# Graph attention on one core: the row factor of batches 2 to 7 through memory instead of through TensorE

## The chip, the core and the metric

The kernel runs on one core of a Trainium2 chip. The time is the device time of the whole program in microseconds, from the start of the launch to its end; a profiled execution also has a span, from the first to the last instruction that the profiler records. Five engines work side by side, each through its own list of instructions in order: TensorE (PE), VectorE (DVE), ScalarE (ACT), GpSimd (POOL) and SyncE (SP). They wait for each other at semaphores only.

## What is computed

Eight batches of a graph with 1024 nodes and 128 features:

```python
h = relu(layernorm(x))                       # x: 8 x 1024 x 128
Wh = h @ W.T                                 # 128 -> 128
si, sj = Wh @ a[:128], Wh @ a[128:]
e = leaky_relu(si[:, :, None] + sj[:, None, :], 0.2)
att = softmax(where(adj > 0, e, -9e15), axis=-1)    # adj: 8 x 1024 x 1024
out = x + elu(att @ Wh)
```

## The kernel before

The exponential of a leaky ReLU of a sum is a maximum of two products, so the softmax needs no 1024 x 1024 exponential. With g = exp(0.8 si) for each row and q = exp(-0.8 sj) for each column, the weight of an edge is max(g, q), and what is left over (b = exp(sj - m)) scales the rows of Wh. VectorE makes the weights of one batch in eight steps, one for each source tile jt of 128 nodes: `edge_weights(n, jt)` (L495) reads `g_row` (1024 values of g, the same on all 128 partitions, in PSUM), `q_col` and `edges` (a very large number where there is an edge, 0 where there is none) and writes `weights[:, jt]`. TensorE multiplies each such tile with the scaled Wh (`v`), eight products into the banks `acc` for a source: `sum_source(n, jt)` for jt 0 to 5, and `finish_tiles(n)` for jt 6 and 7, which begins only when all eight weights are made. In the last batch the sums of sources 4 to 7 run target by target (`finish_last_tiles`).

Beside that, each batch is prepared one batch ahead. VectorE normalises `x` into `xn` (`row_statistics`, `normalise`, L464). TensorE turns it (`fill_hT`, L697, into the banks `prep0` and `prep1`), ScalarE applies the ReLU on the way to `hT` (`prepare`, L305 and L310), TensorE multiplies with W and the two vectors (`fill_wh`, the projection, L708, into `prep2`, `prep0`, `prep1`), ScalarE copies the result to `wh` (`drain_wh`, L320) and takes g and q from it (`exp_factors`, L331 and L332; `g_col` is 128 x 8). TensorE spreads g over the partitions with eight transposes of a broadcast column (`fill_g`, L732), which is where `g_row` comes from. `fill_m` (L723, L725) sends the largest sj to all partitions; VectorE reduces it (`score_shift`, L484), and ScalarE's `exp_shifted` (L337) and GpSimd's `scale_rows` (L251) make `v`.

ScalarE also turns the integer adjacency into `edges`, two source tiles at a time (`mark_edges(n, c)`, L343, c from 0 to 3), and does the exponential of the ELU (`exp_of_negative_part`, L348 and L350). After the weights of batch n VectorE does `elu(n - 1)` (L523), and then the weights of batch n + 1, which wait for `g_filled`.

The order on every engine is written out by hand; nothing reorders it. SyncE issues all loads and stores on one queue: for each batch the store of an earlier batch, one load of x (512 KB) and four of the adjacency (`load_adj`, 1 MB each, L198), as `adj_cols` comes free when `mark_edges` has read it. There are eight slots of 1 MB, for two batches.

## Time and profile before

| | us |
|---|---|
| median of 3 runs (lowest, highest) | 164.16 (164.07, 164.45) |
| the profiled execution, its time | 164.22 |
| the profiled execution, its span | 162.4 |
| TensorE busy in the span | 155.1 |
| VectorE busy | 139.6 |
| ScalarE busy | 107.7 |
| GpSimd busy | 60.8 |
| the DMA queue's share of 16 engines' span | 65.3% |

The span lies 1.8 us inside the time of its own execution; sums below are made against that execution. Busy times are sums over one engine; whether an engine sets the end is read from the chain of waits, which goes back from the last instruction to what released it.

### The profile page before, as it was taken

What the parts mean: (1) busy time and instruction counts of PE and PEld (TensorE: products, weight loads), DVE (VectorE), ACT (ScalarE), POOL (GpSimd) and SP (SyncE); (2) the same over time, 40 slices, a digit from 0 to 9 for tenths busy, and PEclk for the clock granted to TensorE, in tenths of its full rate; (3) what the DMA queues carried; (4) which work ended last, traced back from release to release, by engine and by line L of the source; (5) the groups of instructions that cost most, each with busy time, mean ns of one, the idle gap of its engine ahead of it and who ended that gap; (6) DMA issues with size and microseconds to landing.
All of it is one profiled execution on the core that took longest, in us unless ns stands there. A gap on an engine that the chain in (4) does not pass through costs nothing.

```text
span 162.4 us, 3405 instructions
## 1 busy us (share of the span) xinstructions
PE 155.1 (95%) x1357; PEld 153.9 (95%) x1357; DVE 139.6 (86%) x253; ACT 107.7 (66%) x158; POOL 60.8 (37%) x43
## 2 busy tenths in 40 slices
PE   7999999989999999999999999999999999999950
PEld 7989999979999999999999999999999999999950
DVE  1857998999989998899889999899889809899693
ACT  3069949997986499476976499467967778131260
POOL 2442321444172804544261804543261404540520
PEclk9999999999999999999999999999999999999996
DMA  5999999999998997199916996199703000210042
GB/s 158 303 400 429 421 426 415 419 420 418 422 416 335 408 422 309 52 359 416 428 48 200 387 428 278 76 352 424 317 2 129 4 0 0 94 41 0 4 182 85
DMA packets 7794, 42.32 MB, mean 261 GB/s; under 512 B 864, under 2 KB 1504, under 8 KB 3808
## 3 DMA queue, kind: packets, MB, share of 16 engines
q1 hardware_dynamic: 7776, 42.08, 65.3%
q8 instruction: 12, 0.20, 0.5%
q14 instruction: 6, 0.05, 0.1%
HBM read 37.88 MB, written 4.19 MB: 259 GB/s over the span
## 4 chain that ended last, share of the span: by engine, by line
PE 90%; DVE 7%; ACT 1%; issue 0%; DVEq 0%
PE acc L740 65%; PE prep L708 9%; PE g_row L732 4%; PE prep L697 4%; PE acc L780 4%; DVE weights L495 2%; DVE xn L464 1%; PE acc L715 1%; DVE xn L624 1%; PE prep L723 1%; DVE num L604 1%; DVE hT L610 1%; DVE y L617 1%; ACT y L407 1%; PE prep L725 1%; PE prep L740 1%
## 5 line engine op out<-in xcount | busy, mean ns | idle before, releaser
L740 PE MATMUL acc<-v,weights 128*128 128x129 f32 x1008 | 118.2, 275 | 0.0
L740 PEld LDWEIGHTS acc<-v,weights 128*128 128x128 f32 x1008 | 115.2, 192 | 0.3 <-DVE weights L495 0.2
L495 DVE SCALAR_TENSOR_TENSOR weights<-g_row,q_col,edges 128x1024 f32<-128x1024 f32 x63 | 78.1, 1275 | 4.6 <-PE g_row L732 4.1
L343 ACT ACTIVATE edges<-adj_cols 128x2048 bf16<-128x2048 int32 x31 | 58.8, 1908 | 23.8 <-DVE weights L495 23.5
L251 POOL TENSOR_TENSOR v<-wh,b_col 128x1032 f32<-128x1032 f32 (+2 forms) x9 | 15.5, 1721 | 43.3 <-ACT b_col L337 39.6
L257 POOL TENSOR_TENSOR y<-num,rden 128x1024 f32<-128x1024 f32 x7 | 13.3, 1898 | 22.5 <-DVE rden L519 22.5
L263 POOL TENSOR_TENSOR res<-ey,xs 128x1024 f32<-128x1024 f32 x7 | 16.5, 2358 | 13.9 <-DVE ey L523 13.9
L464 DVE SCALAR_TENSOR_TENSOR xn<-xs,stats,rstd 128x128 f32<-128x128 f32 x64 | 19.1, 361 | 0.1
L246 POOL TENSOR_TENSOR rstd<-var,neg_half 128x8 f32<-128x8 f32 (+1 forms) x9 | 13.5, 1505 | 13.5 <-DVE var L453 13.0
L708 PE MATMUL prep<-w_all,hT 128*128 128x130 f32 x128 | 15.9, 276 | 0.0
L708 PEld LDWEIGHTS prep<-w_all,hT 128*128 128x128 f32 x128 | 15.0, 191 | 0.0
L448 DVE BATCH_NORM_STATS2 stats<-xs 128x6 f32<-128x256 f32 x32 | 11.4, 415 | 3.2 <-DMA xs<-in_x 3.1
L305 ACT ACTIVATE hT<-prep 128x512 f32<-128x512 f32 x16 | 9.3, 587 | 6.9 <-PE prep L697 6.9
L348 ACT ACTIVATE ey<-y 128x1024 f32<-128x1024 f32 x7 | 7.3, 1044 | 6.0 <-POOL y L257 6.0
L320 ACT ACTIVATE wh<-prep 128x390 f32<-128x390 f32 (+1 forms) x24 | 9.6, 455 | 2.3 <-PE prep L708 2.3
L513 DVE TENSOR_TENSOR num<-acc,tiny_row 128x387 f32<-128x387 f32 (+1 forms) x21 | 10.0, 509 | 0.1
L697 PE MATMUL prep<-ident,xn 128*128 128x128 f32 x64 | 8.7, 273 | 0.6 <-DVE xn L464 0.6
L523 DVE SCALAR_TENSOR_TENSOR ey<-ey,y 128x1024 f32<-128x1024 f32 x7 | 8.7, 1238 | 0.0
L732 PE MATMUL g_row<-ident,g_col 128*128 128x128 f32 x64 | 8.3, 273 | 0.0
L697 PEld LDWEIGHTS prep<-ident,xn 128*128 128x128 f32 x64 | 7.3, 141 | 0.8 <-DVE xn L464 0.8
L407 ACT ACTIVATE y<-num,rden 128x128 f32<-128x128 f32 x8 | 2.7, 391 | 7.8 <-DVE rden L608 7.8
L780 PE MATMUL acc<-idle 128*128 128x128 f32 x34 | 6.9, 381 | 1.1 <-DVE idle L525 1.1
(59 smaller groups left out, 82.0 us busy)
## 6 DMA issues: line engine op xcount, KB each, us to landing
adj_cols<-in_adj_turned SPq DMA_DIRECT2D x31, 1024.0 KB, 13.6
xs<-in_x SPq DMA_DIRECT2D x7, 512.0 KB, 6.4
out<-res SPq DMA_DIRECT2D x7, 512.0 KB, 3.0
adj_cols<-in_adj_turned SPq DMA_DIRECT2D x2, 512.0 KB, 7.6
xs<-in_x SPq DMA_DIRECT2D x2, 256.0 KB, 3.0
out<-xn SPq DMA_DIRECT2D x2, 192.0 KB, 2.4
w_all<-in_params SPq DMA_DIRECT2D x1, 129.0 KB, 4.0
out<-xn SPq DMA_DIRECT2D x2, 64.0 KB, 1.6
```

What stands on the lines that cost most here:

```text
L246: nc.gpsimd.tensor_tensor(rstd[:, t0:t1], var[:, t0:t1], neg_half[:, t0:t1], ALU.pow).then_inc(rstd_ready, 1)
L251: nc.gpsimd.tensor_tensor(v[:, n % 2, t0:t1], wh[:, n % 2, t0:t1, 2:2 + NW], b_col[:, t0:t1].unsqueeze(2).to_broadcast([P, t1 - t0, NW]), ...
L257: nc.gpsimd.tensor_tensor(tiles(y[:, :]), num[:, :, 0:D], spread(rden[:, :], TILES), ALU.mult).then_inc(y_ready, 1)
L263: nc.gpsimd.tensor_tensor(res[:, :], ey[:, :], xs[:, n], ALU.add).then_inc(res_ready, 1)
L343: nc.scalar.activation(edges[:, 2 * c:2 * c + 2], adj_cols[:, slot], ACT.Relu, scale=LARGE).then_inc(edges_ready, 1)
L464: done = nc.vector.scalar_tensor_tensor(xn[:, t * D:(t + 1) * D], x_of(n, t, t + 1), stats[:, n % 2, t, 1:2], rstd[:, t:t + 1].to_broadcas ...
L495: nc.vector.scalar_tensor_tensor(weights[:, jt], g_row[:, :], q_col[:, n % 2, jt:jt + 1], edges[:, jt], ALU.max, ALU.min).then_inc(weighte ...
L697: last = nc.tensor.transpose(prep[half][:, t * P:(t + 1) * P], xn[:, (half * HT + t) * D:(half * HT + t + 1) * D], ident[:, :])
L708: last = nc.tensor.matmul(bank[:, (t - t0) * UW:(t - t0 + 1) * UW], hT[:, t * P:(t + 1) * P], u[:, :], start=True, stop=True)
L732: last = nc.tensor.transpose(g_row[:, t * P:(t + 1) * P], g_col[:, t:t + 1].to_broadcast([P, P]), ident[:, :])
L740: return nc.tensor.matmul(bank_of(i, n), weights[:, jt, i * P:(i + 1) * P], v[:, n % 2, jt], start=jt == 0 and (i % 3 == 0 or alone), stop ...
L780: last = nc.tensor.matmul(acc[1][:, 0:P], idle[:, :], idle[:, :], start=True, stop=True)
```

## The change

From batch 2 on g is spread over the partitions by two DMAs and a copy. TensorE turns `g_col` with one transpose into 8 x 128 (`turn_factor`), ScalarE copies that to `g_turned` and issues a DMA of 4 KB to memory (`drain_turned`), then waits for it and issues a second DMA that reads the 4 KB row once for each of 128 partitions into `g_wide`, 512 KB in all (`spread_factor`), and when that has landed and the weights of the batch before are made, copies `g_wide` to `g_row` (`copy_factor`). Both DMAs are on ScalarE's own queue. Batches 0 and 1 keep `fill_g`.

```diff
+            def drain_turned(n):
+                act.wait_ge(g_turn_filled, n - SPREAD + 1)
+                wait(act, g_written, 16 * (n - SPREAD))
+                nc.scalar.activation(g_turned[:, :], prep[0][0:TILES, 0:P], ACT.Copy).then_inc(g_turned_ready, 1)
+                act.wait_ge(g_turned_ready, n - SPREAD + 1)
+                act.dma_start(g_rows[n].rearrange("o (t p) -> (o t) p", p=P), g_turned[:, :]).then_inc(g_written, 16)
+
+            def spread_factor(n):
+                act.wait_ge(g_written, 16 * (n - SPREAD + 1))
+                act.wait_ge(g_filled, n)
+                act.dma_start(g_wide[:, :], g_rows[n].to_broadcast([P, N])).then_inc(g_spread, 16)
+
+            def copy_factor(n):
+                act.wait_ge(g_spread, 16 * (n - SPREAD + 1))
+                act.wait_ge(weighted, TILES * n)
+                nc.scalar.activation(g_row[:, :], g_wide[:, :], ACT.Copy).then_inc(g_filled, 1)
...
+            for n in range(1, LAST):
+                prepare(n + 1)
+                for i in range(len(WH_FILLS)):
+                    drain_wh(n + 1, i)
+                exp_factors(n + 1)
+                negative_part(n - 1)
+                drain_turned(n + 1)
+                exp_of_negative_part(n - 1)
+                mark_edges(n + 1, 0)
+                spread_factor(n + 1)
+                exp_shifted(n + 1)
+                drain_sum(n + 1)
+                mark_edges(n + 1, 1)
+                copy_factor(n + 1)
+                mark_edges(n + 1, 2)
+                mark_edges(n + 1, 3)
...
                 edge_weights(n, 4)
+                if n < LAST:
+                    score_maxima(n + 1)
...
                 edge_weights(n, 5)
-                if n < LAST:
-                    score_maxima(n + 1)
...
+            def turn_factor(n):
+                pe.wait_ge(factors_ready, n + 1)
+                pe.wait_ge(drained, DRAINS * (n + 1))
+                nc.tensor.transpose(prep[0][0:TILES, 0:P], g_col[:, :], ident[:, :]).then_inc(g_turn_filled, 1)
...
                 sum_source(n, 0)
-                sum_source(n, 1)
                 for i in range(len(WH_FILLS)):
                     fill_wh(n + 1, i)
+                sum_source(n, 1)
+                turn_factor(n + 1)
                 sum_source(n, 2)
-                sum_source(n, 3)
                 fill_m(n + 1)
-                sum_source(n, 4)
-                sum_source(n, 5)
-                fill_g(n + 1)
+                for jt in range(3, STREAMED):
+                    sum_source(n, jt)
                 finish_tiles(n)
```

TensorE's list in batch 1, from the last products of source 0 on (`acc2`). Before, source 1 (`acc0` to `acc2`) stands ahead of the projection of batch 2 (`prep2`, `prep0`, `prep1`):

```order
L740 MATMUL acc2<-v,weights 128x129
L740 MATMUL acc0<-v,weights 128x129 [waits weighted]
L740 MATMUL acc0<-v,weights 128x129 x2
L740 MATMUL acc1<-v,weights 128x129 x3
L740 MATMUL acc2<-v,weights 128x129 x2
L708 MATMUL prep2<-w_all,hT 128x130 [waits drained,sum_drained]
L708 MATMUL prep2<-w_all,hT 128x130 x2
L708 MATMUL prep0<-w_all,hT 128x130 [waits drained]
L708 MATMUL prep0<-w_all,hT 128x130 x2
```

Now the projection comes straight behind source 0, and the one transpose of `g_col` behind source 1:

```order
L778 MATMUL acc2<-v,weights 128x129
L741 MATMUL prep2<-w_all,hT 128x130 [waits drained,sum_drained]
L741 MATMUL prep2<-w_all,hT 128x130 x2
L741 MATMUL prep0<-w_all,hT 128x130 [waits drained]
L741 MATMUL prep0<-w_all,hT 128x130 x2
L741 MATMUL prep1<-w_all,hT 128x130 [waits drained]
L741 MATMUL prep1<-w_all,hT 128x130
L778 MATMUL acc0<-v,weights 128x129 [waits weighted]
L778 MATMUL acc0<-v,weights 128x129 x2
L778 MATMUL acc1<-v,weights 128x129 x3
L778 MATMUL acc2<-v,weights 128x129 x2
L774 MATMUL prep0<-ident,g_col 8x128 [waits drained,factors_ready]
```

The projection moved up by one source. At the other end of the same batch TensorE's list before is source 5, the eight transposes of `fill_g`, sources 6 and 7 (x15 and the product ahead of it), and the turning of the next batch's `xn`:

```order
L740 MATMUL acc<-v,weights 128x129 [waits weighted]
L740 MATMUL acc<-v,weights 128x129 x7
L732 MATMUL g_row<-ident,g_col 128x128 [waits weighted,factors_ready]
L732 MATMUL g_row<-ident,g_col 128x128 x7
L740 MATMUL acc<-v,weights 128x129 [waits weighted]
L740 MATMUL acc<-v,weights 128x129 x15
L697 MATMUL prep<-ident,xn 128x128 [waits drained,xn_ready]
L697 MATMUL prep<-ident,xn 128x128 x3
```

Now, from source 5 on:

```order
L778 MATMUL acc<-v,weights 128x129 [waits weighted]
L778 MATMUL acc<-v,weights 128x129 x7
L778 MATMUL acc<-v,weights 128x129 [waits weighted]
L778 MATMUL acc<-v,weights 128x129 x15
L730 MATMUL prep<-ident,xn 128x128 [waits g_turned_ready,drained,xn_ready]
L730 MATMUL prep<-ident,xn 128x128 x3
```

The eight transposes and their wait are gone, and the turning waits for `g_turned_ready` too. ScalarE's list before, from the second marking of batch 2 (`adj_loaded5` is a slot of the adjacency) to the first of the next:

```order
L343 ACTIVATE edges<-adj_cols 128x2048 [waits weighted,adj_loaded5]
L320 ACTIVATE wh<-prep2 128x3x130 [waits v_ready,prep_filled]
L320 ACTIVATE wh<-prep0 128x3x130 [waits prep_filled]
L320 ACTIVATE wh<-prep1 128x2x130 [waits prep_filled]
L331 ACTIVATE g_col<-wh 128x8 [waits wh_ready]
L332 ACTIVATE q_col<-wh 128x8
L348 ACTIVATE ey<-y 128x1024 [waits y_ready]
L350 ACTIVATE ey<-ey 128x1024 [waits neg_ready]
L337 ACTIVATE b_col<-wh,minus_m 128x8 [waits m_ready]
L326 ACTIVATE tiny_row<-prep2 128x128 [waits num_copied,m_ready]
L343 ACTIVATE edges<-adj_cols 128x2048 [waits weighted,adj_loaded6]
L343 ACTIVATE edges<-adj_cols 128x2048 [waits weighted,adj_loaded7]
L343 ACTIVATE edges<-adj_cols 128x2048 [waits weighted,adj_loaded0]
```

Now, from the negative part of the ELU on:

```order
L370 ACTIVATE ey<-y 128x1024 [waits y_ready]
L347 ACTIVATE g_turned<-prep0 8x128 [waits g_written,g_turn_filled]
L349 DMA g_rows<-g_turned 8x128 [waits g_turned_ready]
L374 ACTIVATE ey<-ey 128x1024 [waits neg_ready]
L365 ACTIVATE edges<-adj_cols 128x2048 [waits weighted,adj_loaded4]
L354 DMA g_wide<-g_rows 128x1024 [waits g_filled,g_written]
L342 ACTIVATE b_col<-wh,minus_m 128x8 [waits m_ready]
L331 ACTIVATE tiny_row<-prep2 128x128 [waits num_copied,m_ready]
L365 ACTIVATE edges<-adj_cols 128x2048 [waits weighted,adj_loaded5]
L359 ACTIVATE g_row<-g_wide 128x1024 [waits weighted,g_spread]
L365 ACTIVATE edges<-adj_cols 128x2048 [waits weighted,adj_loaded6]
L365 ACTIVATE edges<-adj_cols 128x2048 [waits weighted,adj_loaded7]
```

Two DMA issues, the copy of the 8 x 128 block and the copy to `g_row` have come in, each with its wait, and all four markings of a batch now lie behind its projection, the last two behind the copy to `g_row`.

## Rows read from the trace of the kernel before

**Rows 1.** The page, part 1: busy time, share of the span, instructions of each engine.
```profile
PE 155.1 (95%) x1357; PEld 153.9 (95%) x1357; DVE 139.6 (86%) x253; ACT 107.7 (66%) x158; POOL 60.8 (37%) x43
```
**Rows 2.** Chain that ended last, in order of time: start us, us, what.
```profile
33.84 3.72 PE acc L740 x32
...
83.15 0.87 PE g_row L732 x8
84.03 3.57 PE acc L740 x32
87.60 0.87 PE prep L697 x8
...
92.05 1.79 PE prep L708 x16
...
101.31 0.87 PE g_row L732 x8
```
**Rows 3.** Timeline, DVE, 82 to 103 us: start, us, line, operation, [idle before].
```profile
82.20 1.22 DVE L523 SCALAR_TENSOR_TENSOR ey<-ey,y 128x1024 f32<-128x1024 f32 x1
84.06 2.48 DVE L495 SCALAR_TENSOR_TENSOR weights<-g_row,q_col,edges 128x1024 f32<-128x1024 f32 x2 [0.64 <-PE g_row L732]
...
97.78 0.29 DVE L484 TENSOR_REDUCE minus_m<-prep 128x1 f32<-128x128 f32 x1 [0.64 <-PE prep L725]
...
100.37 1.22 DVE L523 SCALAR_TENSOR_TENSOR ey<-ey,y 128x1024 f32<-128x1024 f32 x1
102.23 2.48 DVE L495 SCALAR_TENSOR_TENSOR weights<-g_row,q_col,edges 128x1024 f32<-128x1024 f32 x2 [0.64 <-PE g_row L732]
```
**Rows 4.** Groups by line and form, ACT: busy us, mean ns, idle before.
```profile
L343 ACT ACTIVATE edges<-adj_cols 128x2048 bf16<-128x2048 int32 x31 | 58.8, 1908 | 23.8 <-DVE weights L495 23.5 <-DMA adj_cols<-in_adj_turned 0.2
...
L305 ACT ACTIVATE hT<-prep 128x512 f32<-128x512 f32 x16 | 9.3, 587 | 6.9 <-PE prep L697 6.9
...
L350 ACT ACTIVATE ey<-ey 128x1024 f32<-128x1024 f32 x7 | 7.4, 1058 | 0.2
L348 ACT ACTIVATE ey<-y 128x1024 f32<-128x1024 f32 x7 | 7.3, 1044 | 6.0 <-POOL y L257 6.0
```
**Rows 5.** Timeline, ACT, batch 1.
```profile
30.26 5.51 ACT L343 ACTIVATE edges<-adj_cols 128x2048 bf16<-128x2048 int32 x3
```
**Rows 6.** Timeline, DVE, the step from batch 1 to batch 2.
```profile
45.88 1.36 DVE L523 SCALAR_TENSOR_TENSOR ey<-ey,y 128x1024 f32<-128x1024 f32 x1
47.74 2.48 DVE L495 SCALAR_TENSOR_TENSOR weights<-g_row,q_col,edges 128x1024 f32<-128x1024 f32 x2 [0.49 <-PE g_row L732]
```
**Rows 7.** The page, part 6: DMA issues, count, KB each, us to landing.
```profile
out<-res SPq DMA_DIRECT2D x7, 512.0 KB, 3.0
...
out<-xn SPq DMA_DIRECT2D x2, 64.0 KB, 1.6
```
**Rows 8.** The load of x issued at 86.3 us, 0.4 us behind a 512 KB store.
```profile
L193 SPq DMA_DIRECT2D xs<-in_x x1: 433/433/433, 86.3 to 86.3; - x1
...
DMA to landing us min/median/max: 4.5/4.5/4.5
```
**Rows 9.** The fourth adjacency load of batch 3, issued at 34.0 us (duration of issue, ns).
```profile
L198 SPq DMA_DIRECT2D adj_cols<-in_adj_turned x1: 327/327/327, 34.0 to 34.0; - x1
...
DMA to landing us min/median/max: 18.1/18.1/18.1
```
**Rows 10.** The store issued at 49.7 us on the same queue.
```profile
DMA to landing us min/median/max: 3.8/3.8/3.8
```
**Rows 11.** Windows of 2 us: busy of PE, PEld, DVE, ACT, POOL, clock, DMA share, GB/s.
```profile
98.00:100.00 2.00, 2.00 (x20) 2.00 (x19) 2.00 (x3) 1.90 (x3) 1.51 (x1) 1.00 0.96 401
100.00:102.00 2.00, 2.00 (x20) 2.00 (x20) 1.58 (x2) 1.83 (x2) 0.74 (x2) 1.00 0.13 53
```
**Rows 12.** Timeline, DVE, the last batch.
```profile
138.55 2.48 DVE L495 SCALAR_TENSOR_TENSOR weights<-g_row,q_col,edges 128x1024 f32<-128x1024 f32 x2 [0.57 <-PE g_row L732]
...
142.72 7.20 DVE L495 SCALAR_TENSOR_TENSOR weights<-g_row,q_col,edges 128x1024 f32<-128x1024 f32 x6
```

More of the change, by code:

```diff
@@ L12, with graph_attention_kernel @@
 AX = mybir.AxisListType
-def graph_attention_kernel(nc, x, adj, adj_turned, params, out):
+def graph_attention_kernel(nc, x, adj, adj_turned, params, g_rows, out):
     BATCHES, P, TILES, D = x.shape
@@ L37, in graph_attention_kernel @@
     LAST = BATCHES - 1
+    SPREAD = 2
     STREAMED = TILES - 2
@@ L71, in graph_attention_kernel @@
         g_col = sb("g_col", [P, TILES])
+        g_wide = sb("g_wide", [P, N])
+        g_turned = sb("g_turned", [TILES, P])
         tiny_row = sb("tiny_row", [P, 2, NW])
@@ L106, in graph_attention_kernel @@
         g_filled, v_ready = sem("g_filled"), sem("v_ready")
+        g_written, g_spread = sem("g_written"), sem("g_spread")
+        g_turn_filled, g_turned_ready = sem("g_turn_filled"), sem("g_turned_ready")
         g_head_filled, head_weighted = sem("g_head_filled"), sem("head_weighted")
@@ L344, in mark_edges, with negative_part, exp_of_negative_part @@
                                      scale=LARGE).then_inc(edges_ready, 1)
-            def exp_of_negative_part(n):
+            def negative_part(n):
                 act.wait_ge(y_ready, n + 1)
                 nc.scalar.activation(ey[:, :], y[:, :], ACT.Relu, scale=-1.0).then_inc(neg_ready, 1)
+            def exp_of_negative_part(n):
                 act.wait_ge(neg_ready, n + 1)
@@ L385, in _ @@
             exp_factors(1)
-            for n in range(BATCHES):
-                if n < LAST:
-                    mark_edges(n + 1, 0)
-                    if n > 0:
-                        prepare(n + 1)
-                    mark_edges(n + 1, 1)
-                    if n > 0:
-                        for i in range(len(WH_FILLS)):
-                            drain_wh(n + 1, i)
-                        exp_factors(n + 1)
-                if n > 0:
-                    exp_of_negative_part(n - 1)
-                if n < LAST:
-                    exp_shifted(n + 1)
-                    drain_sum(n + 1)
-                    mark_edges(n + 1, 2)
-                    mark_edges(n + 1, 3)
+            mark_edges(1, 0)
+            mark_edges(1, 1)
+            exp_shifted(1)
+            drain_sum(1)
+            mark_edges(1, 2)
+            mark_edges(1, 3)
+            for n in range(1, LAST):
[14 more added lines that the diff above has]
+                mark_edges(n + 1, 3)
+            negative_part(LAST - 1)
+            exp_of_negative_part(LAST - 1)
             for k, (t0, t1) in enumerate(LAST_GROUPS):
@@ L583, in _ @@
                 edge_weights(n, 5)
-                if n < LAST:
-                    score_maxima(n + 1)
                 if n + 2 < BATCHES:
@@ L695, in fill_hT @@
                 wait(pe, wh_ready if half else drained, n if half else DRAINS * n)
+                if not half:
+                    wait(pe, g_turned_ready, n - SPREAD)
                 for t in range(HT):
@@ L814, in _ @@
                 sum_source(n, 0)
-                sum_source(n, 1)
                 for i in range(len(WH_FILLS)):
                     fill_wh(n + 1, i)
+                sum_source(n, 1)
+                turn_factor(n + 1)
                 sum_source(n, 2)
-                sum_source(n, 3)
                 fill_m(n + 1)
-                sum_source(n, 4)
-                sum_source(n, 5)
-                fill_g(n + 1)
+                for jt in range(3, STREAMED):
+                    sum_source(n, jt)
                 finish_tiles(n)
             pe.wait_ge(smax_ready, 1)
+            pe.wait_ge(g_turned_ready, BATCHES - SPREAD)
             nc.tensor.transpose(prep[0][:, 0:P], smax_all[:, 0:1].to_broadcast([P, P]), ident[:, :]
@@ L885 @@
         args.append(nc.dram_tensor(f"in_{name}", value.shape, mybir.dt.from_np(value.dtype), kind="ExternalInput").ap())
+    args.append(nc.dram_tensor("g_rows", (batches, 1, nodes), FP32, kind="Internal").ap())
     args.append(nc.dram_tensor("out", rows.shape, FP32, kind="ExternalOutput").ap())
```

## The prediction

> **What bounds the kernel now.** First I read the busy shares [rows 1]: TensorE is busy 155.1 of 162.4 us, but that alone doesn't say that it sets the end. The chain of waits does [rows 2]: from 33.84 us on it runs through TensorE without a break, until the last batch. One period can be read off the two calls of L732: 101.31 - 83.15 = 18.16 us. In it lie eight sources of 16 matrix instructions (two take 3.57, so 14.28 in all), the turning 0.87, the projection 1.79, the eight transposes of g 0.87, and 0.35 for the shift. So TensorE is the bound, and work taken off it counts in full until another engine is late.
>
> The next engine is VectorE. From one first weight to the next it takes 102.23 - 84.06 = 18.17 us, two waits of 0.64 us among it, for the shift and for g [rows 3]. Without them it needs 16.9. From the first weight to the end of the eighth it is 100.37 - 84.06 - 0.64 = 15.7, and the ELU takes the other 1.2. So there is 1.26 us per batch to be had before VectorE is the bound.
>
> **What is removed and added on TensorE.** Eight transposes cost 0.87 us [rows 2]; one stays, with 8 columns of weights in place of 128. The nearest row is one of the eight, 0.11; it might be 0.05, hardly more than 0.15. I take 0.11. Net 0.76 us per batch for six batches, 4.6 us. The period becomes 17.40. The projection, the shift and `score_maxima` only move; their durations stay. Moving the projection before source 1 costs nothing if `hT` is there. The markings that used to stand between are behind it now, and I cost that below.
>
> **What is added on ScalarE.** Per batch: the copy to `g_row` (1024 columns; the nearest row is L348 with 1.04, and half of it, from PSUM, is 0.59 at L305 [rows 4]; taken 1.05, between 0.95 and 1.2), the copy of 8 x 128 (about 0.25), and two DMA issues of 0.33 to 0.43 each, as SyncE's are [rows 8, 9]. ScalarE has the time: 107.7 us busy [rows 1] plus 6 x 2.1. What matters is the order, since it now stands still for the written row, for the spread row, and for the eighth weight, with two markings of 1.9 us [rows 4] and the next batch's `prepare` queued behind. SyncE's loads wait for those markings.
>
> **The chain that is new.** Let P be the start of `finish_tiles(n)`. TensorE: 3.57 + 0.87 + 1.79 (source 0) + 1.79 (projection) + 1.79 (source 1) + 0.11 = 9.9. ScalarE then: release 0.15, small copy and its own semaphore 0.35, issue 0.35, exponential 1.06, marking 1.87 [rows 4]: the spread is issued at P + 13.8. The 4 KB write has 3.3 us for itself behind the issue, exponential and marking. A 64 KB store lands in 1.6 and a 512 KB one in 3.0 [rows 7], so I take 2, hidden; its cover ends at 3.3. Then comes L, issue to landing of the 512 KB spread, and 1.25 for the copy with its two releases. The first weight of batch n + 2 can start at P + 15.05 + L, and its `finish_tiles` 15.75 later. Two periods are thus at least 30.8 + L. TensorE's own two are 34.8: up to L = 4.0 the chain is hidden.
>
> ScalarE has a loop of its own: copy 1.15, markings 3.7, first half of `hT` 0.7 [rows 4], TensorE's projection, source 1 and transpose 3.7, and from there to the issue of the spread 3.8. That is 13.0 + L for each period. It exceeds 17.40 from L = 4.4 and the old 18.16 from L = 5.2. The projection is not late below that: `hT`'s first half is there 5.6 us after the old batch's last weight, TensorE wants it at 6.2.
>
> **What L is.** No row shows a broadcast read or ScalarE's queue. From below: a 512 KB load issued 0.4 us behind a 512 KB store lands in 4.5 [rows 8]; the store's bytes are 1.25 us at some 420 GB/s, 0.4 of it gone by then, so alone it would take 3.6; an idle 512 KB store takes 3.0 [rows 7]; I take 3.2 for an idle spread. But the spread is issued while the adjacency comes in. At the place that answers to P + 13.8 (84.03 + 13.8 = 97.8) the DMAs move 401 GB/s until 100 us, then 53 [rows 11]; the new period brings the issue some 1.2 us nearer to the loads' start, so 3.5 us of loads, 1.4 MB, lie ahead. If the two queues share the engines evenly, the spread's 1.25 us of bytes doubles: L = 3.2 + 1.25, some 4.4 (4.9 from the 3.6). If it stood behind all that was issued, L = 3.2 + 3.5 = 6.7. The one pair of rows on crowding is on one queue: the fourth load of batch 3 lands at 34.0 + 18.1 = 52.1, the store issued at 49.7 lands at 53.5 [rows 9, 10], 1.4 us behind it. A transfer in the crowd costs what is ahead of it, little more. I take 4.4, with 3.0 and 6.7 as ends; batch 7 has no loads beside it and gets 3.2.
>
> The Trainium skill, DMA: Bandwidth & Descriptors, section Queues, rings and completion order, has each DMA engine go round its queues a packet at a time, which makes L the shared 4.4 and not 6.7; no row here shows two such queues.
>
> **The sum.** The first spread: TensorE's source 0 of batch 1 starts at 33.84 [rows 2]; the markings that run to 35.8 now end at 34.0, as the third has moved [rows 5]; so `hT` is in time. Projection, source 1 and the transpose end at 39.3, the spread is issued at 43.15. First weight of batch 2: 43.15 + 4.4 + 1.25 = 48.8, where it was 47.74 [rows 6]: a loss of 1.1. P of batch 1 is 33.84 + 17.40 - 4.44 = 46.8. Now step by step, S the first weight of a batch, each the later of chain (P + 19.45) and VectorE (S + 16.9), and P the later of 17.40 and S + 15.8:
> S3 66.25, P2 64.6; S4 84.05, P3 82.0; S5 101.45, P4 99.8; S6 119.25, P5 117.2; S7 136.15 (VectorE; the chain with 3.2 would give 135.45).
> It was 138.55 [rows 12]. In the last batch the eighth weight ends at 142.72 + 7.12 = 149.84, 11.3 behind the first, and TensorE needs it at 149.67: the last batch is tied to VectorE already, so what S7 gains the end gains. 138.55 - 136.15 = 2.4. The profiled execution goes from 164.22 to **161.8 us**. Its time is 0.06 from the median, which changes nothing. Of the 4.6 us taken off TensorE, 2.2 go back: at the first spread, and wherever the chain or VectorE is the later of the two.
>
> **Rivals.**
> *The chain stays hidden* (L below 4.0 in the crowd, 3.2 say). For: an idle transfer of this size needs no more [rows 7]. Then P5 = 116.4, S7 = 116.4 + 18.25 = 134.7, gain 3.9: 160.3; with L = 2.6 it is 159.7.
> *ScalarE parked in front of `copy_factor`, slower than before.* Place: ScalarE waits for the spread, and two markings and the next `prepare` wait behind it, then TensorE at the projection. S2 = 44.4 + L, four loops of 13.0 + L, 16.9 for the last: S7 = 113.3 + 5 L. This meets 138.55 at L = 5.05, and each further us costs five. L = 5.5: 166.5. L = 6: 169.0. For: 128 reads of one 4 KB row may be slower than 128 rows, the adjacency queue is deep, and 3.2 leaves only 1.85 for all of it. Against: even sharing, 1.25. A write slower than 3.3 us adds to the same sum and decides in the same way.
> The Trainium skill, DMA: Bandwidth & Descriptors, section Latency and other measured facts, puts HBM access at 0.2 us on average and 2 us at high load. An estimate from that page is L = 6.2 and a time near 170; the store that landed 1.4 us behind a load in the crowd [rows 9, 10] speaks against it.
> *The spread is served behind the whole backlog*, L = 6.7: S7 = 146.8, 172 us. Nothing in the profile excludes it; that it is another queue speaks against.
> *The change doesn't do what it says:* TensorE is relieved, but VectorE's last batch keeps the end. It is partly in the sum (S7); in full it would need an S2 later by over 3 us.
>
> **Chances.** Forecast case (L 4.0 to 4.95) 0.42; hidden chain 0.19; L within 0.1 of the break-even, no difference, 0.07; ScalarE parked 0.27; behind the backlog 0.05. A measurement here can tell about 0.2%, 0.33 us. Faster 0.61, same 0.07, slower 0.32. The range leaves out the lowest half of a tenth and the slow cases from L = 5.9 on: 159.8 to 168.5.
>
> **What would show it.** TensorE's period 17.4 to 17.8, with waits of some 0.4 us ahead of `finish_tiles`, released by VectorE's weights; VectorE's wait for g no longer from L732 but from the copy on ScalarE, 0.1 to 1 us; the wait for the shift gone, since it is filled 2 us earlier; ScalarE waiting for the spread ahead of its copy 1 to 1.5 us, hardly at all for the write. Landing of the spread 4.4 in batches 2 to 6 and 3.2 in batch 7; of the write 2. TensorE waiting at the projection for `hT` would mean that ScalarE's loop is the bound, and the time above 164. A landing above 5 us, or a write above 3.3, makes the prediction wrong.

## The result, and the profile after

| us | before | after |
|---|---|---|
| median (lowest, highest; runs) | 164.12 (163.87, 164.45; 4) | 175.68 (174.90, 176.17; 4) |
| profiled execution, its span | 164.22, 162.4 | 176.17, 174.4 |
| TensorE, VectorE, ScalarE busy | 155.1, 139.6, 107.7 | 156.3, 144.0, 115.1 |

The ratio is 1.068 (95% interval 1.063 to 1.073): 11.6 us slower, where 161.8 was forecast, and outside the forecast's range. Here and below medians are over all executions, while ratios and intervals leave out those that fell in a slower state, which some executions of any kernel do.

The page of the kernel after, parts 1 and 4 and the row of the spread from part 6, against [rows 1]:

```profile
PE 156.3 (90%) x1315; PEld 153.3 (88%) x1315; DVE 144.0 (83%) x253; ACT 115.1 (66%) x170; POOL 61.5 (35%) x43
...
PE 63%; DMA 17%; DVE 11%; issue 3%; ACT 3%; DVEq 0%
PE acc L778 44%; DMA g_wide<-g_rows 9%; PE prep L741 9%; DMA g_rows<-g_turned 8%; DVE weights L526 5%; PE acc L818 3%; PE prep L730 3%; ACT g_row L359 2%; DVE num L544 1%; DVE xn L495 1%; PE g_row L765 1%; DVE xn L655 1%; PE acc L748 1%; DVE num L635 1%; DVE hT L641 1%
...
g_wide<-g_rows ACTq DMA_DIRECT2D x6, 512.0 KB, 3.8
```

TensorE went from 95% busy to 90%, and the two new transfers are 17% of the chain that ended last, 30 us. The 4 KB write has nearly as large a share (8%) as the 512 KB spread (9%). The waits of the kernel after (engine, line, waited for: us in all, times, longest) name the ring:

```profile
DVE weights L526 <- ACT g_row L359: 11.4, 4, 5.3
PE acc L778 <- DVE num L544: 9.2, 5, 5.2
ACT g_row L359 <- DMA g_wide<-g_rows: 9.2, 4, 5.2
...
ACT b_col L342 <- DMA g_rows<-g_turned: 5.3, 3, 2.2
```

VectorE waits for g, ScalarE's copy waits for the spread, ScalarE's `b_col` for the write that stands ahead of it, and TensorE for `num` (L544): VectorE's copies of the banks of the batch before. The last one is not in the prediction at all.

The chain of waits of the kernel after (start us, us, what), first spread and one full period:

```profile
39.46 4.57 DMA g_rows<-g_turned
...
44.05 8.03 DMA g_wide<-g_rows
...
56.25 4.09 PE acc L778 x16
60.34 2.93 PE prep L741 x16
...
82.89 4.29 DMA g_rows<-g_turned
...
87.20 4.39 DMA g_wide<-g_rows
...
91.62 1.04 ACT g_row L359
...
93.88 1.27 DVE weights L526
95.16 0.47 DVE num L544
95.62 1.19 DVE weights L526
96.82 0.48 DVE num L544
...
97.34 1.38 PE acc L778 x10
98.72 1.79 PE prep L741 x16
100.51 1.79 PE acc L778 x16
102.29 0.12 PE prep L774
...
102.44 0.28 ACT g_turned L347
...
102.74 5.02 DMA g_rows<-g_turned
...
107.77 3.80 DMA g_wide<-g_rows
...
111.60 1.04 ACT g_row L359
```

The loop closes within one period. From the first weight (92.68) VectorE makes three weights and copies the banks 0 and 1 between them; TensorE's source 0 goes on to bank 1 only when that bank has been copied (97.34); then the rest of source 0, projection, source 1, transpose, small copy, and the write is issued at 102.74, **10.06 us behind the first weight**. Write and spread follow, then 1.10 for the copy and its release. With W for the write and L for the spread, issue to landing:

period = 10.06 + W + L + 1.10 = 11.16 + W + L; here 11.16 + 5.02 + 3.80 = 19.98, and 112.66 - 92.68 = 19.98.

It meets the old 18.16 at W + L = 7.0, and TensorE's new 17.40 at 6.2. In batch 5 the sum was 8.8, in batch 4 8.7.

ScalarE's timeline of the kernel after, at batch 3 (start us, us, engine line, operation; ACTq is the issue of a DMA):

```profile
65.49 0.29 ACTq L349 DMA_DIRECT2D g_rows<-g_turned  x1
65.83 1.06 ACT L374 ACTIVATE ey<-ey 128x1024 f32<-128x1024 f32 x1 [0.37 <-ACT g_turned L347]
66.72 0.34 ACTq L354 DMA_DIRECT2D g_wide<-g_rows  x1
66.80 1.89 ACT L365 ACTIVATE edges<-adj_cols 128x2048 bf16<-128x2048 int32 x1
```

In the program the marking stands ahead of the spread's issue. At 66.72 the spread was issued all the same before the marking began, 1.23 us behind the write: nothing covers the write, it counts from its issue. And the write takes 1.23 us there and 4.3 in batch 4 (82.89 in the chain above). The windows of the kernel after (us, busy and count of PE, PEld, DVE, ACT, POOL, granted clock, DMA share, GB/s) tell the one from the other:

```profile
58.00:60.00 2.00, 2.00 (x10) 2.00 (x11) 1.93 (x7) 0.43 (x1) 1.59 (x1) 0.50 1.00 422
...
64.00:66.00 2.00, 2.00 (x20) 1.98 (x19) 2.00 (x5) 1.42 (x4) 0.00 (x0) 1.00 0.43 176
```

The loads ran dry during the window from 64 us on, because the late first batch had stopped the markings; batch 3's transfers found idle DMAs. They show a second cost too: behind TensorE's idle time of 5.2 us its granted clock was 0.50, the lower of the two levels (1.2 of 2.4 GHz), and source 0 and the projection took 4.09 and 2.93 us, where 1.79 each is normal: 3.4 us. The ring felt 3.2 of it, in two periods: the next two writes were issued 12.3 and 11.0 us behind the first weight in place of 10.06 (65.49 - 53.16 and 82.89 - 71.88).

Batch by batch (W from the write's issue to the spread's, L from there to the landing):

| batch | 2 | 3 | 4 | 5 | 6 | 7 |
|---|---|---|---|---|---|---|
| W | 4.6 | 1.2 | 4.3 | 5.0 | 2.8 | 1.9 |
| L | 8.0 | 3.8 | 4.4 | 3.8 | 3.7 | 3.3 |
| first weight | 53.16 | 71.88 | 92.68 | 112.66 | 131.90 | 148.34 |
| behind the kernel before | 5.4 | 6.0 | 8.6 | 10.4 | 11.5 | 9.8 |

The 12.0 us of span: 5.4 from the first spread, 6.1 in the four periods behind it, 1.7 back in the last, where hardly a load runs, 0.8 more until the eighth weight of the last batch (10.6), and 1.4 behind the last VectorE operation, at the last 64 KB stores. That last piece is no accident of one trace: the span ends 2.25 us behind that operation in the kernel before and 2.3 in e3, the two that keep `fill_g` in every batch, and 3.3 to 4.1 in the kernel after and in the other fourteen experiments, with transfers or without. Why, no run shows.

### The profile page after: what moved, and what is told of

Same layout as the page of the kernel before. It is cut to its first block, busy times and chain, and to the rows that moved or that the text cites. A ratio compares the mean times of both kernels' runs of the same rounds, so it can differ in the third digit from the quotient of the medians.

```text
span 174.4 us, 3363 instructions
## 1 busy us (share of the span) xinstructions
PE 156.3 (90%) x1315; PEld 153.3 (88%) x1315; DVE 144.0 (83%) x253; ACT 115.1 (66%) x170; POOL 61.5 (35%) x43
## 4 chain that ended last, share of the span: by engine, by line
PE 63%; DMA 17%; DVE 11%; issue 3%; ACT 3%; DVEq 0%
PE acc L778 44%; DMA g_wide<-g_rows 9%; PE prep L741 9%; DMA g_rows<-g_turned 8%; DVE weights L526 5%; PE acc L818 3%; PE prep L730 3%; ACT g_row L359 2%; DVE num L544 1%; DVE xn L495 1%; PE g_row L765 1%; DVE xn L655 1%; PE acc L748 1%; DVE num L635 1%; DVE hT L641 1%
## 5 line engine op out<-in xcount | busy, mean ns | idle before, releaser
L778 PE MATMUL acc<-v,weights 128*128 128x129 f32 x1008 | 122.1, 280 | 9.2 <-DVE num L544 9.2
L778 PEld LDWEIGHTS acc<-v,weights 128*128 128x128 f32 x1008 | 118.2, 195 | 11.1 <-DVE weights L526 8.7
L526 DVE SCALAR_TENSOR_TENSOR weights<-g_row,q_col,edges 128x1024 f32<-128x1024 f32 x63 | 78.1, 1274 | 12.3 <-ACT g_row L359 11.4
L365 ACT ACTIVATE edges<-adj_cols 128x2048 bf16<-128x2048 int32 x31 | 58.0, 1898 | 0.0
L256 POOL TENSOR_TENSOR v<-wh,b_col 128x1032 f32<-128x1032 f32 (+2 forms) x9 | 16.2, 1797 | 48.6 <-ACT b_col L342 44.4
L325 ACT ACTIVATE wh<-prep 128x390 f32<-128x390 f32 (+1 forms) x24 | 10.6, 461 | 14.3 <-PE prep L741 14.3
L741 PE MATMUL prep<-w_all,hT 128*128 128x130 f32 x128 | 17.5, 294 | 0.0
L741 PEld LDWEIGHTS prep<-w_all,hT 128*128 128x128 f32 x128 | 16.9, 211 | 0.0
L554 DVE SCALAR_TENSOR_TENSOR ey<-ey,y 128x1024 f32<-128x1024 f32 x7 | 13.8, 1976 | 0.0
L359 ACT ACTIVATE g_row<-g_wide 128x1024 f32<-128x1024 f32 x6 | 6.2, 1026 | 9.2 <-DMA g_wide<-g_rows 9.2
L544 DVE TENSOR_TENSOR num<-acc,tiny_row 128x387 f32<-128x387 f32 (+1 forms) x21 | 10.0, 508 | 1.7 <-PE acc L778 1.6
L374 ACT ACTIVATE ey<-ey 128x1024 f32<-128x1024 f32 x7 | 7.4, 1057 | 2.5 <-ACT g_turned L347 2.5
## 6 DMA issues: line engine op xcount, KB each, us to landing
adj_cols<-in_adj_turned SPq DMA_DIRECT2D x31, 1024.0 KB, 11.1
```

The lines of the kernel that those rows point to most:

```text
L256: nc.gpsimd.tensor_tensor(v[:, n % 2, t0:t1], wh[:, n % 2, t0:t1, 2:2 + NW], b_col[:, t0:t1].unsqueeze(2).to_broadcast([P, t1 - t0, NW]), ...
L365: nc.scalar.activation(edges[:, 2 * c:2 * c + 2], adj_cols[:, slot], ACT.Relu, scale=LARGE).then_inc(edges_ready, 1)
L526: nc.vector.scalar_tensor_tensor(weights[:, jt], g_row[:, :], q_col[:, n % 2, jt:jt + 1], edges[:, jt], ALU.max, ALU.min).then_inc(weighte ...
L544: nc.vector.tensor_tensor(num[:, t0:t1], src, tiny_row[:, n % 2:n % 2 + 1, :].to_broadcast([P, t1 - t0, NW]), ALU.add).then_inc(num_copied, 1)
L554: nc.vector.scalar_tensor_tensor(ey[:, :], ey[:, :], -1.0, y[:, :], ALU.add, ALU.max).then_inc(elu_ready, 1)
L741: last = nc.tensor.matmul(bank[:, (t - t0) * UW:(t - t0 + 1) * UW], hT[:, t * P:(t + 1) * P], u[:, :], start=True, stop=True)
```

## The experiments

The theory after this trace: the crowd, that is the loads under way on the same DMA engines, lengthens both transfers, and the ring of 11.16 + W + L carries it into every batch. The recorded expectations (set off below) call it theory A up to e11, and K from e12 on. Against it stood: the new order of the work costs by itself (O, there rival C), the extra ScalarE work does (S), 128 reads of one row are slow (R, there rival G), and the queue of loads ahead is too deep or its rows too large (Q, there theories J and M). All diffs are against the kernel after. e2, e8, e9, e11 and e15 were run four to six times, each of the others once; the kernel before ranges from 163.9 to 165.7 beside them, so of the single runs only differences well above a microsecond are read from the time, and the rest from rows. The kernel before ran beside each on the same chip: 164.65 beside the first four, 164.09 beside the next four, 164.29 beside e9 and e10, 164.14 beside e11 and e12, 164.07 beside the last three.

### e1: no crowd

```diff
             def load_adj(n, c):
...
+                if n > 2:
+                    return
```

(The wait of the markings for these loads is shortened to the loads that are made; the output is not that of the reference.)

> The adjacency loads of batches 3 to 7 are left out (the markings read what lies in the slots). Theory A, the transfers are late because they share the DMA engines with these loads: write and spread behave as those in the changed kernel's batch 7, with no loads beside them (spread issued within 1.9 us of the write, landed in 3.3), VectorE no longer waits for the copy from batch 3 on, TensorE's period falls to 17.4, and the time is 160 to 163 us, with the first spread (batch 2) lighter too. Rival B, the way through memory is slow by itself: write 4.3 to 5.0 and spread 3.8 to 4.4 stay, time 172 to 176. Rival C, the new order on ScalarE costs it: as B, with the waits in front of the projection, not in front of the transfers.

161.47 us. The spread's own rows in the trace of e1 end with:

```profile
DMA to landing us min/median/max: 3.4/3.6/4.4
```

Two copies to `g_row`, two periods apart, on ScalarE's timeline of e1 (start us, us, line, operation, idle before):

```profile
62.79 1.03 ACT L361 ACTIVATE g_row<-g_wide 128x1024 f32<-128x1024 f32 x1 [0.17 <-DVE weights L528]
97.58 1.03 ACT L361 ACTIVATE g_row<-g_wide 128x1024 f32<-128x1024 f32 x1 [0.17 <-DVE weights L528]
```

That is 17.40 for each period, and they wait for VectorE's weights, not for the DMA. W is 1.2 (2.5 to 2.6 in batches 2 and 7), L 3.4 to 4.4, W + L 4.6 to 6.1, always under the 6.2 at which the ring reaches 17.40. Without the loads the change brings the period that was predicted. Rival B, the way slow by itself, is out.

### e3: the order alone

```diff
-                drain_turned(n + 1)
...
-                spread_factor(n + 1)
...
-                copy_factor(n + 1)
...
-                turn_factor(n + 1)
...
+                fill_g(n + 1)
```

> Only the new order is kept (projection behind source 0, markings behind the projection, maxima earlier); g_row is filled by TensorE's eight transposes as in the kernel before, and no transfer or copy is added. Theory A: the order costs nothing, period 18.16, time 164 within 0.5. Rival C: ScalarE's order makes TensorE wait at the projection, 166 or more.

165.73 us, 1.1 above the kernel before and above the 164 within 0.5 that was expected. The chain of e3:

```profile
13.27 2.17 PE prep L736 x10
...
84.59 0.87 PE g_row L760 x8
...
102.75 0.87 PE g_row L760 x8
```

The calls of `g_row` are 18.16 apart, as before [rows 2]. The 1.4 us stand at the very start: before batch 0's sources, which begin at 15.44 here and at 14.03 in the kernel before, ten matrix instructions took 2.17 instead of 1.12, at the lower clock (0.50 granted from 12 to 15 us). That lies ahead of all that was reordered for batches 2 to 7. The order costs nothing there; O is out.

### e4: the order and ScalarE's work, without transfers

```diff
-                act.dma_start(g_rows[n].rearrange("o (t p) -> (o t) p", p=P), g_turned[:, :]).then_inc(g_written, 16)
...
-                spread_factor(n + 1)
...
-                act.wait_ge(g_spread, 16 * (n - SPREAD + 1))
```

> The one transpose, the small copy and the copy to g_row stay, both transfers are left out (g_wide is a constant, so the rows are not those of the reference). It is what the change would bring with a way of no length. Theory A: period 17.4, time 159.5 to 160.5. Rival C: VectorE or ScalarE stands in the way even then, time above 162.

161.08 us, 0.6 above the expected band, period 17.40. The extra copies cost nothing; S is out. It is also the most that this change could give here: 3.6 us against the 164.65 beside it, of 4.6 taken off TensorE. The missing microsecond is not VectorE's. TensorE's last products, in the kernel before and in e4:

```profile
149.34 2.92 PE acc L740 x24
```
```profile
145.00 2.92 PE acc L774 x24
```

TensorE works without a gap up to there, and is 4.34 us earlier though it began batch 0's sources 0.24 later (14.27 against 14.03): all 4.6 arrive. In the last batch it is VectorE that waits for TensorE:

```profile
136.66 1.56 DVE L540 TENSOR_TENSOR num<-acc,tiny_row 128x387 f32<-128x387 f32 x3 [1.27 <-PE acc L774]
```

What is lost lies behind the last VectorE operation, in the 3.5 us in place of 2.25 named above.

### e7 and e5: one transfer at a time

e7 leaves the spread out and keeps the write; e5 leaves the write out and spreads a row of `x`:

```diff
-                act.dma_start(g_wide[:, :], g_rows[n].to_broadcast([P, N])).then_inc(g_spread, 16)
+                act.dma_start(g_wide[:, :], x[n, 0:1].rearrange("o t d -> o (t d)").to_broadcast([P, N])).then_inc(g_spread, 16)
```

> The write and the wait for it stay, the spread is left out (g_wide is a constant, so the rows are not those of the reference). Theory A: the write takes 3 to 5 us beside the loads though no other transfer of ScalarE is there, ScalarE stands still for it 1 to 2 us, but the loop 11.2 + 4.6 stays under 17.4: time 160 to 162. Rival H (write and spread delay each other): write under 2 us.

> The write and the wait for it are left out; the spread reads one row of x for all partitions, loads as in the changed kernel. Theory A: the spread in the crowd 3.8 to 5, from batch 3 on hidden, period 17.4; the first still stands behind the backlog (8 us). Time 163 to 166. Rival F (the spread alone binds): 170 or more.

e7: 164.54 us, not the expected gain, and 3.5 more than e4. The write takes 4.3 to 5.0 in the crowd. ScalarE's timeline of e7 behind the write of batch 5, which was issued at 94.44:

```profile
99.43 0.31 ACT L343 ACTIVATE b_col<-wh,minus_m 128x8 f32<-128x8 f32 x1 [1.82 <-DMA g_rows<-g_turned]
...
101.61 1.02 ACT L358 ACTIVATE g_row<-g_wide 128x1024 f32<-128x1024 f32 x1
```

The expectation's ring, 11.2 + W, leaves out what ScalarE has on its list between the wait for the write and the copy: `b_col`, `tiny_row` and the second marking, 2.2 us. From a copy to the next write's issue it is 11.1, so without a spread the ring is 11.1 + W + 2.2, longer than 17.40 as soon as W passes 4.1. The copies of e7 are 17.55, 17.70, 18.34 and 17.64 us apart, with W 4.3, 4.4, 5.0 and 4.4: the sum to within 0.1. So the write alone already binds, by 1.6 us over four periods. Against e4 1.2 us lie at the start, where batch 0's sources begin at 15.47 instead of 14.27, 0.8 between there and the first weight of batch 2, 2.2 in the four periods behind it (e4 makes the first of them in 16.9), and 0.8 come back later.

e5: 167.72 us, L 7.5 to 9.2 in the crowd (5.1 in batch 6, 3.7 in batch 7), above the 3.8 to 5 and the 163 to 166 that were expected. So each transfer suffers, the 4 KB one by 3 to 4 us, the 512 KB one by 4 to 5. That the spread is shorter in the kernel after (3.8 to 4.4) has a plain reason: there it is issued 4 to 5 us later, behind the write, when less of the loads is left (behind the spread at 87.20 the DMAs move 260 GB/s from 88 to 90 us and 59 from 90 to 92, where they moved 418 to 436 while the write ran); e8, below, bears this out.

### e6: 128 different rows

```diff
+                act.dma_start(tiles(g_wide[:, :]), x[n]).then_inc(g_spread, 16)
```

in place of e5's line.

> As the run without the write, but the 512 KB come from 128 different rows of x. If the repeated row costs anything, this spread lands earlier (rival G: under 3.5 us where the other takes 4.4); theory A: within 0.3 us of it and the same time.

167.95 us. The rows of the 512 KB read in e5 end with:

```profile
DMA to landing us min/median/max: 3.7/7.6/9.2
```

and in e6 with:

```profile
DMA to landing us min/median/max: 4.2/7.6/9.0
```

One row read 128 times costs what 128 rows cost, and the times of the two kernels are 0.2 us apart, as expected. R is out.

### e2 and e8: the loads moved out of the way

e2 lets the loads of batch m start only when the spread of batch m - 1 has landed, e8 when its write has:

```diff
+                if c == 0:
+                    wait(sp, g_spread, 16 * (n - SPREAD))
```

(e8: `g_written`.)

> All loads are made; the four adjacency loads of batch m (from 3 on) wait until the spread of batch m-1 has landed. Theory A: the DMAs are free while write and spread run, so as without the loads: write under 2 us, spread 3.3, period 17.4 to 17.6, time 160 to 163, faster than both kernels. The loads have 17 us to bring 4 MB and are first needed some 11 us after their issue. Rival B: 172 to 176 as before. Rival D, the loads then come late for the markings: ScalarE waits for the adjacency, time 166 or more.

> All loads are made; those of batch m (from 3 on) now wait until the 4 KB write of batch m-1 has landed, and not until the spread has. The 5 MB of a period take 12 us, so they are through some 14 us after the write and 3 us before the next one. Theory A (the write is what suffers, by 3 us, when the loads run): write 1.2 to 2, spread in the crowd 4.4 to 5, and by the loop 11.2 + write + spread = 17.0 to 17.4: TensorE's 17.4 holds, time 161 to 163. Rival B (the way is slow by itself): above 168. Rival E (the spread suffers from the start of the loads as the write did): spread above 6 us, time 166 or more.

e2: 169.07 us (167.33 to 170.99), ratio 1.022 (1.018 to 1.027). The gain that theory A promised did not come. L falls to 3.5 to 4.9, but 5 MB at some 420 GB/s are 12 us, and reach up to the next write: W 1.3 to 4.6. e8: 170.86 us, ratio 1.034 (1.029 to 1.039), again not the expected 161 to 163; what came is the case called rival E, a spread above 6 us. The chain of e8:

```profile
60.15 1.21 DMA g_rows<-g_turned
...
61.38 6.67 DMA g_wide<-g_rows
...
97.80 1.22 DMA g_rows<-g_turned
...
99.04 6.60 DMA g_wide<-g_rows
```

With the write alone on the DMAs it is 1.2 in batches 2 to 6 (2.9 in batch 7, with hardly a byte under way; e1 has 2.5 there and the kernel after 1.9, and no run says why), and the spread, with the stream of loads beside it from its first to its last byte, 6.2 to 6.8. The ring gives 11.16 + 1.2 + 6.6 = 19.0; the two spreads shown are two periods, 99.04 - 61.38 = 37.7, apart, 18.8 each. That is the cleanest pair of prices: **1.2 against 4.3 to 5.0 for 4 KB, 3.4 against 6.2 to 6.8 for 512 KB.**

### e9, e10, e11: a shorter ring

If the ring is the cause, making its fixed part shorter must pay. Two edits: the banks are copied ahead of the third weight, and the transpose stands in the middle of source 1 with its small copy ahead of the ELU's negative part.

```diff
-                if n in (1, LAST):
+                if n > 0:
...
+                    if turned and i == 4:
+                        turn_factor(n + 1)
```

e9 has e2's gate beside it, e11 e8's, e10 none.

> The loop of the runs so far is: first weight, 10.1 us to the issue of the write, write W, spread L, 1.1 us of copy. Here the 10.1 are shortened to some 8.2: VectorE copies all three banks before its third weight (1.25 us earlier for TensorE's source 0), and the transpose of g stands in the middle of source 1 with ScalarE's small copy ahead of the negative part (0.65). The loads wait for the spread as in the gated run, where W + L was 7.0 to 9.5. Theory A (loop): 9.3 + 7.5 to 8.5 is under 17.4 in most batches, time 161.5 to 164.5, equal to the kernel before or faster. Rival I (the loads follow the spread, the write comes nearer to them, and W grows by what the loop is shortened): 167 to 169 as the gated run.

> The same shortening without the gate. Theory A: 9.3 + 8.7 = 18.0 per batch in place of 20 in the middle, the first spread still late by 5 us: time 168 to 171. Rival I: W grows by what is gained, 174 or more.

> Both shortened places, and the loads of batch m wait for the write of batch m-1, not for its spread. The loop is 9.5 + write + spread; with the loads behind the write these were 1.2 and 6.6, so 17.3, under TensorE's 17.4. Theory A: write 1.2, spread 6.2 to 6.8, period 17.4 to 17.6, time 161.3 to 163.5, faster than both kernels. Rival L (the loads, 12 us of them, now reach the next write 17.4 us later): write above 3, time 166 or more.

e9: 166.93 us (165.58 to 168.36), ratio 1.014 (1.008 to 1.019): the best version with both transfers, about 1% better than e2 by the ratios, and still slower than before by 0.8 to 1.9%, close to the 167 to 169 of the case called rival I. The write is issued 8.45 behind the first weight, 1.6 earlier (1.9 were expected), but W is now 4.6 to 5.2 in batches 3 to 7: an earlier write meets more of the loads and gives much of it back. e10: 173.15 us, 2.5 under the kernel after, between the two cases of its expectation; W up to 5.0, L 8.5 at the first. e11: 170.57 us, ratio 1.037 (1.034 to 1.039), a clear miss. The chain of e11, two of its spreads (in the other batches up to 6: 6.4, 8.2 and 9.3):

```profile
59.65 8.31 DMA g_wide<-g_rows
...
98.53 6.58 DMA g_wide<-g_rows
```

I had put L at e8's value. SyncE's queue in e11 at these two places:

```profile
59.34 2.02 SPq L205 DMA_DIRECT2D adj_cols<-in_adj_turned  x4
...
98.57 1.29 SPq L205 DMA_DIRECT2D adj_cols<-in_adj_turned  x3
```

Where the loads were issued first, by 0.3 us (59.34 against 59.65), the spread took 8.3; where the spread was first, by 0.04 us (98.53 against 98.57), 6.6. Both queues wait for the same write, and which of them starts first is worth some 2 us: in all five batches of e8 the spread was first and took 6.2 to 6.8, in e11 it was first twice (6.4 and 6.6) and last by 0.3 us three times (8.2 to 9.3). The edit itself made it last. ScalarE's timeline of e11, the exponential of the ELU in the same two batches:

```profile
59.50 1.06 ACT L376 ACTIVATE ey<-ey 128x1024 f32<-128x1024 f32 x1
...
98.29 1.06 ACT L376 ACTIVATE ey<-ey 128x1024 f32<-128x1024 f32 x1
```

With the small copy moved ahead of the negative part, the exponential too stands between the write and the spread, and the spread isn't issued before it starts: 59.65 is 0.15 behind 59.50, though SyncE had seen the write land by 59.34. So part of e11's miss is a price of the shortening, and not of the loads. The ring is confirmed (its fixed part shrank by 1.6 us), but its two transfers are no constants: they depend on what is in flight when they are issued.

### e12 to e15: depth and row size of the loads

e12 never has more than one adjacency load (1 MB) of a batch in flight from batch 3 on; e13 and e14 split each load in two and in four, with rows of 4 KB and 2 KB instead of 8 KB; e15 is e14 with e10's shorter ring. (The first expectation speaks of 4 KB rows; those of the unsplit loads are 8 KB.)

```diff
+                if n > 2 and c > 0:
+                    sp.wait_ge(adj_loaded[slot - 1], 16 * (n // 2 + 1))
```
```diff
+                for t in range(2):
+                    for j in range(0, N, 2 * N // PIECES):
+                        sp.dma_start(adj_cols[:, slot, t, j:j + 2 * N // PIECES],
+                                     adj_turned[n, :, 2 * c + t, j:j + 2 * N // PIECES]).then_inc(adj_loaded[slot], 16)
```

> The changed kernel, but from batch 3 on SyncE issues an adjacency load only when the one before it has landed, so never more than 1 MB of them is in flight. It says what the 3 us of the write come from. Theory J (what SyncE's queue has outstanding): write under 3 us, spread under 5 in every batch, though the DMAs stay busy. Theory K (any stream of 4 KB rows on the same DMA engines does it, however short its queue): write 4 to 5 where it meets a load, as in the changed kernel. The time is worse or equal by either, since the loads take longer: 170 to 178.

> The changed kernel, with each 1 MB adjacency load from batch 2 on made in two, one source tile each, so rows of 4 KB per partition in place of 8 KB; the bytes are the same. Theory M (ScalarE's descriptors wait for a number of the loads' rows in each DMA engine): the write's excess over 1.2 us halves, 4.6 to about 3; spread 3.5 to 4; time 168 to 172. Theory K (any stream costs it, whatever the rows): write 4 to 5 and 173 to 177.

> The same with four loads for each, rows of 2 KB. Theory M: write near 2, spread near 3.7, 11.2 + 5.7 under 17.4 in the middle, time 163 to 167. Theory K: as with 4 KB. The DMA rate may fall with the smaller rows; that would show in the GB/s of the first 40 us, where batches 0 and 1 keep theirs.

> Rows of 2 KB and the two shortened places (9.5 + write + spread). Theory M: the loop is under 17.4 from batch 3 on, time 161.5 to 164.5. Theory K: as the run with the shortened places alone, 171 to 174.

| | us | W | L, landing min / median / max |
|---|---|---|---|
| after | 175.68 | 1.2 to 5.0 | 3.3 / 3.8 / 8.0 |
| e12 | 182.14 | 3.9 to 5.4 | 3.7 / 4.6 / 5.3 |
| e13 | 175.90 | 2.5 to 4.8 | 3.5 / 4.1 / 7.3 |
| e14 | 178.59 | 2.8 to 4.9 | 3.7 / 4.1 / 6.9 |
| e15 | 173.83 (1.042 to 1.064 times before) | 1.6 to 4.8 | median 4.5 |

None of it makes the write shorter, and theories J and M are both out. One load in flight is as bad for it as four, so what is queued behind the running load is not what the write waits for; 8, 4 or 2 KB rows make no difference either. Q is out, as far as depth from 1 MB up and rows down to 2 KB go. e12 and e14 cost time of their own: gaps between loads in e12, and a rate of some 390 instead of 420 GB/s in e14. What inside the DMA engines makes 4 KB wait 3 to 4 us stays open.

## Why the prediction was wrong

**Right.** TensorE's new period of 17.40 (e1, e4); the copy to `g_row`, 1.05 taken, 1.03 measured; order and ScalarE's work at no cost (e3, e4); that a repeated row reads no dearer (e6); that the wait for the shift nearly goes. That only part of TensorE's 4.6 us is left even without transfers is so too (e4: 3.6), but not for the reason given, a last batch tied to VectorE: there VectorE waits 1.27 us for TensorE, and the rest is lost at the last stores. "A write above 3.3" was named among what makes the forecast wrong, and that is what happened. The rival in which ScalarE is parked describes it, but it had a chance of 0.27 and its dearest case was 169.

**The first step that failed: the write, "I take 2, hidden; its cover ends at 3.3".** It took 4.3 to 5.0 in the crowd. The 2 stood between a 64 KB store's 1.6 and a 512 KB one's 3.0 [rows 7], both of them rows in which few loads were under way; the crowd was priced for the large transfer only. The cover was no cover either: with a short write the spread goes out at once, ahead of the marking (66.72), so every microsecond of W lies in the ring. W and L had to be summed, and the limit is on the sum: 7.0. e7 shows the write binding with no spread at all.

**The second: L by even sharing, 4.4.** In batches 4 to 6 it measured 3.7 to 4.4, which looks like a hit. It is not: the write ahead of it had used up the time in which the loads ran. Where the loads run throughout, it is 6.2 to 6.8 (e8) and 7.5 to 9.2 (e5), and 8.0 at the first spread, against 4.4. The Trainium skill, DMA: Bandwidth & Descriptors, section Queues, rings and completion order, from which the prediction read an even share, says that each DMA engine takes the queues in turn a packet at a time; e8's 6.6 is above the 4.4 to 4.9 of an even share, so the trace does not agree with that reading. That 6.6 is near the 6.7 given for standing behind the backlog is chance: in e8 the loads were issued behind the spread, and nothing lay ahead of it. The Trainium skill, DMA: Bandwidth & Descriptors, section Latency and other measured facts, gives 2 us for an HBM access at high load; the estimate from it, a time near 170, was put aside on the strength of two rows from one queue [rows 9, 10]. It pointed the right way; the 4 KB write paid 3 to 4 us more in the crowd than alone, more than that figure.

**The third: a coupling that was missed.** The prediction let TensorE run from P to P with only `finish_tiles` tied to VectorE, and so had 30.8 + L for two periods, and from ScalarE 13.0 + L for one. In fact source 0 of the next batch needs the banks to be copied; VectorE copies bank 1 behind its third weight, and that copy ends 4.6 us behind the start of the first weight. So a late g delays the projection, and with it the next write, by the same amount: 11.16 + W + L each period. The predicted ScalarE loop, with what the write needs beyond 3.3 added, is 9.7 + W + L, and breaks even at 8.5. The true one is 1.5 longer, some 6 us over four periods: with the right W and L of batches 4 and 5 (8.7 and 8.8) the prediction's own formula would still have said 18.4 to 18.5, hardly slower than before. (The step from P to the spread's issue, put at 13.8, adds up to 13.7 from its own terms, which changes nothing.) That the clock costs another 3.2 us over two periods and 1.6 in a third (124.28 is 11.6 behind 112.66) was in no term of the sum.

**The sum.** The first weight of batch 2 was put at 48.8 and came at 53.16: 1.3 from the write beyond its cover, 3.6 from the spread (8.0 for 4.4), 0.5 gained elsewhere. From there to batch 7 the prediction had 87.35 us, the trace 95.18: the coupling, W and L beyond the break-even, and the clock. e4 to the kernel after: 161.1 to 175.7, by the two transfers and what follows from them. e1 to it: 161.5 to 175.7, by what the loads do to them, since the loads alone cost nothing (e4 makes them all).

## What to carry to other kernels

A small DMA in a dependency ring is priced by what else is on the DMA engines when it is issued, not by its size: beside a full stream of loads it took 4 to 5 us for 4 KB that took 1.2 alone, and twice the idle time or more for 512 KB. Before putting a round trip through memory between two batches, write the ring down to its closing link (here 11.16 + W + L, through a bank copy on an engine the change does not touch) and compare it with the period; count in it too what stands on the waiting engine's list behind the wait (e7). And when an engine is relieved by less than a microsecond per batch, a ring with two transfers in it must have that much slack under load, not idle.

## What the runs showed of the hardware

- A write of 4 KB on ScalarE's queue, from its issue to what it released: 1.2 us with idle DMAs (e8, batches 2 to 6; 2.9 in batch 7), 4.3 to 5.0 beside loads on SyncE's queue (kernel after, batches 2, 4 and 5), 3.9 to 5.4 with one load in flight (e12), and 4.2 to 4.9 in most batches with rows of 4 and 2 KB (e13, e14).
- Two queues released by the same event: 0.3 us in the order of issue moved the landing of 512 KB from 6.4 to 6.6 up to 8.2 to 9.3 (e11, five batches; e8, spread first in all five, 6.2 to 6.8).
- A DMA of ScalarE was issued before the operation listed ahead of it had begun (66.72, marking at 66.80).
- VectorE slowed down beside GpSimd. In the kernel before the ELU's operation on VectorE takes 1.22 us [rows 3]; in the kernel after it took up to 2.71, where `b_col` comes late and sets `v` on GpSimd going at the same time. The timeline of the kernel after:

```profile
87.98 1.91 POOL L256 TENSOR_TENSOR v<-wh,b_col 128x1032 f32<-128x1032 f32 x1 [6.33 <-ACT b_col L342]
88.26 2.71 DVE L554 SCALAR_TENSOR_TENSOR ey<-ey,y 128x1024 f32<-128x1024 f32 x1
```

  The group of this operation in the page after has a mean of 1.98 us, in e7, with the write, 1.88, and 1.25 in e4 and e5, which make no write. At 108.18 it took 1.21, and `v` beside it 2.61 in place of 1.91. In batches 3 and 7, where VectorE goes on without a wait, the copy to `g_row` had ended at 71.76 and 148.22 and the first weight began at 71.88 and 148.34, so it cost next to nothing in this kernel. That the two operations share something was not tried by itself.
- TensorE's clock fell to the lower level (0.50 granted) behind one idle time of 5.2 us, and stayed there for source 0 and most of the projection. In batch 5 it fell again behind idle times of 1.4 and 0.7 us (ten instructions of source 0 took 2.52 us in place of 1.38), while idle times of 1.3 and 0.7 us one batch earlier left it at 1.00.
